# A graph MLP stage: four buffers each for the new x and its turned rows, and stores issued without waiting for each one

## What was changed

The new x (`x1`) and its turned rows (`x1nT`) get four buffers, one for each subtile of a block. GpSimd's stores count on two semaphores each, for even and odd subtiles; a store waits only for the last one on its own semaphore, and GpSimd no longer waits for a store that it has just issued. VectorE and ScalarE wait for the store of the same subtile of the block before. The turned store of a block's last subtile moves behind the first rows' store of the next block. At the end GpSimd waits for all stores.

```diff
-        x1 = [sb(f"x1_{k}", [P, DIM]) for k in range(2)]
+        x1 = [sb(f"x1_{k}", [P, DIM]) for k in range(CH)]
-        x1nT = [sb(f"x1nT{k}", [P, CH, P]) for k in range(2)]
+        x1nT = [sb(f"x1nT{k}", [P, CH, P]) for k in range(CH)]
...
@@ scalar: turned(b, n, s)
-                act.wait_ge(x1nT_free, b * CH + s + 1)
+                if b:
+                    act.wait_ge(x1nT_stored[s % 2], (b - 1) * 32 + (s // 2 + 1) * 16)
@@ vector: first_half(b, k, n, s)
-                dve.wait_ge(x1_free, b * CH + s + 1)
+                if b:
+                    dve.wait_ge(x1_stored[s % 2], (b - 1) * 32 + (s // 2 + 1) * 16)
@@ gpsimd
             def store_x1(b, n, s):
                 r = subtiles(n)[s]
                 pool.wait_ge(x1_ready, b * CH + (AHEAD + s + 1))
-                pool.dma_start(c.x1[bass.ds(b * BT + s * P, r), :], x1[s % 2][0:r, :]).then_inc(x1_stored, 16)
-                pool.wait_ge(x1_stored, b * (16 * CH) + 16 * (s + 1))
-                pool.sem_inc(x1_free, 1)
+                if b or s >= 2:
+                    pool.wait_ge(x1_stored[s % 2], b * 32 + s // 2 * 16)
+                pool.dma_start(c.x1[bass.ds(b * BT + s * P, r), :], x1[s][0:r, :]).then_inc(x1_stored[s % 2], 16)
 
             def store_x1nT(b, n, s):
                 r = subtiles(n)[s]
                 pool.wait_ge(x1nT_ready, b * CH + (AHEAD + s + 1))
+                if b or s >= 2:
+                    pool.wait_ge(x1nT_stored[s % 2], b * 32 + s // 2 * 16)
                 pool.dma_start(c.x1n[:, bass.ds(b * BT + s * P, r)].rearrange("(c p) t -> p c t", p=P),
-                               x1nT[s % 2][:, :, 0:r]).then_inc(x1nT_stored, 16)
-                pool.wait_ge(x1nT_stored, b * (16 * CH) + 16 * (s + 1))
-                pool.sem_inc(x1nT_free, 1)
+                               x1nT[s][:, :, 0:r]).then_inc(x1nT_stored[s % 2], 16)
 
             def body(b, k, n, after):
                 ns = len(subtiles(n))
                 for s in range(ns):
                     store_x1(b, n, s)
+                    if s == 0 and b:
+                        store_x1nT(b - 1, BT, CH - 1)
                     if s >= 1:
                         store_x1nT(b, n, s - 1)
-                store_x1nT(b, n, ns - 1)
+                if not after:
+                    store_x1nT(b, n, ns - 1)
...
+            for stored in (x1_stored, x1nT_stored):
+                pool.wait_ge(stored[0], FULL * 32 + 16)
+                pool.wait_ge(stored[1], FULL * 32)
```

More of the change, by code:

```diff
@@ L1670, in gnn_stage @@
         h_mm, hid_ready, h_hi_ready, h_ready = sem("h_mm"), sem("hid_ready"), sem("h_hi_ready"), sem("h_ready")
-        acc_mm, x1_ready, x1_stored, x1_free = sem("acc_mm"), sem("x1_ready"), sem("x1_stored"), sem("x1_free")
+        acc_mm, x1_ready, x1_stored = sem("acc_mm"), sem("x1_ready"), [sem(f"x1_stored{k}") for k in range(2)]
         raw1_ready, mv1_ready, std1_ready, rstd1_ready = sem("raw1_ready"), sem("mv1_ready"), sem("std1_ready"), sem("rstd1_ready")
         x1n_ready, x1n_turned, x1nT_ready = sem("x1n_ready"), sem("x1n_turned"), sem("x1nT_ready")
-        x1nT_free, x1nT_stored, parts_added = sem("x1nT_free"), sem("x1nT_stored"), sem("parts_added")
+        x1nT_stored, parts_added = [sem(f"x1nT_stored{k}") for k in range(2)], sem("parts_added")
         block = ctx.enter_context(nc.Block())
@@ L1811, in turned @@
                 act.wait_ge(x1n_turned, b * CH + (s + 1))
-                act.wait_ge(x1nT_free, b * CH + s + 1)
+                if b:
+                    act.wait_ge(x1nT_stored[s % 2], (b - 1) * 32 + (s // 2 + 1) * 16)
                 act.wait_ge(parts_added, b * CH + s)
                 for ch in range(CH):
-                    op = act.activation(x1nT[s % 2][:, ch, 0:r], turn_bank[s % 2][:, ch * P:ch * P + r], ACT.Copy,
+                    op = act.activation(x1nT[s][:, ch, 0:r], turn_bank[s % 2][:, ch * P:ch * P + r], ACT.Copy,
                                         accum_out=part[s % 2][:, ch:ch + 1])
@@ L1895, in first_half @@
                 dve.wait_ge(acc_mm, at)
-                dve.wait_ge(x1_free, b * CH + s + 1)
-                dve.tensor_tensor(x1[s % 2][0:r, :], acc[s % 2][0:r, :], base[k][0:r, s, :], ALU.add
+                if b:
+                    dve.wait_ge(x1_stored[s % 2], (b - 1) * 32 + (s // 2 + 1) * 16)
+                dve.tensor_tensor(x1[s][0:r, :], acc[s % 2][0:r, :], base[k][0:r, s, :], ALU.add
                                   ).then_inc(x1_ready, 1)
                 dve.wait_ge(x1_ready, at + AHEAD)
-                dve.bn_stats(raw1[0:r, :], x1[s % 2][0:r, :]).then_inc(raw1_ready, 1)
+                dve.bn_stats(raw1[0:r, :], x1[s][0:r, :]).then_inc(raw1_ready, 1)
                 dve.wait_ge(raw1_ready, at)
@@ L1910, in second_half @@
                 dve.wait_ge(x1n_turned, b * CH + s)
-                dve.tensor_scalar(x1n[0:r, :], x1[s % 2][0:r, :], mv1[0:r, 0:1], rstd1[0:r, :],
+                dve.tensor_scalar(x1n[0:r, :], x1[s][0:r, :], mv1[0:r, 0:1], rstd1[0:r, :],
                                   ALU.subtract, ALU.mult).then_inc(x1n_ready, 1)
@@ L1970, in _ @@
         def _(pool):
-            pool.sem_inc(x1_free, AHEAD)
-            pool.sem_inc(x1nT_free, AHEAD)
             def store_x1(b, n, s):
```

## The program it belongs to

```python
xn  = layernorm(x)
agg = segment_sum(edge_attr, dst) / max(count, 1)          # 6250 x 64
h   = relu(concat([xn, agg]) @ W1 + b1)                    # 6250 x 1024
x1  = x + xn + h @ W2 + b2 + mix(xn)                       # 6250 x 512: "the new x"
x1n = layernorm(x1)
e   = argmax(softmax(mean(x1n, axis=0) @ Wg + bg))         # one expert for all tokens
out = x1 + gate * (x1n @ We[e] + be[e])
```

## Where the time went without the edit

| | before |
|---|---|
| median of 3 runs | 2339.61 us (2339.5 to 2341.2) |
| profiled execution: time / span | 2349.22 us / 2347.5 us |
| granted TensorE clock, mean | 0.889 |
| busy in the span: PE / DVE / ACT / POOL | 1947.9 / 1221.4 / 562.2 / 1381.0 us |
| first and last new x (start) | 1748.2 us / 2158.8 us |
| issue to landing, median: rows / turned rows | 2.3 us / 3.5 us |

### Its profile

How to read it: one execution, slowest core, us unless ns; L and a number is a source line. 1 busy time by engine, 2 the same in 40 slices (tenths; PEclk the granted TensorE clock), 3 DMA queues, 4 the chain that set the end, 5 groups by cost and what they waited for, 6 DMA issues and landing times. The chain is left out here.

```text
span 2347.5 us, 31355 instructions
## 1 busy us (share of the span) xinstructions
PE 1947.9 (83%) x10775; PEld 1535.1 (65%) x10775; DVE 1221.4 (52%) x3855; ACT 562.2 (24%) x1314; POOL 1381.0 (59%) x948
## 2 busy tenths in 40 slices
PE   1899999999999997887378777777749898897598
PEld 1688888887888885443167666666637676675486
DVE  3533434544443342766356565645467666663475
ACT  1322223322222321111212212111123323332110
POOL 3688888888888886776568878878701111111100
PEclk9999999999999997667678888867869999998799
DMA  9677777877877777988879999998566465542684
GB/s 274 161 153 149 148 126 156 151 151 144 161 145 129 141 139 172 228 194 220 184 160 188 181 191 160 189 181 158 76 194 201 156 184 157 160 145 75 219 310 157
DMA packets 517818, 397.47 MB, mean 169 GB/s; under 512 B 349179, under 2 KB 386315, under 8 KB 517662
## 3 DMA queue, kind: packets, MB, share of 16 engines
q1 hardware_dynamic: 389870, 340.90, 51.4%
q0 software_dynamic: 127792, 54.60, 23.2%
HBM read 242.42 MB, written 152.96 MB: 168 GB/s over the span
## 5 line engine op out<-in xcount | busy, mean ns | idle before, releaser
L272 POOL DMA_INDIRECT table<-edge_sums,edge_row x831 | 1304.9, 1570 | 385.0 <-issue 262.9
L218 DVE SCALAR_TENSOR_TENSOR edge_sel<-edge_dst_all,edge_dst_f,upper 128x128 f32<-128x128 int16 x831 | 316.9, 438 | 105.7 <-PE edge_sum L230 96.9
L324 PE MATMUL pr_out_bank<-pr_norm_xT_hi,pr_w_hi 128*128 128x512 f32 (+1 forms) x832 | 329.7, 396 | 0.0
L230 PEld LDWEIGHTS edge_sum<-edge_attr,edge_sel 128*128 128x128 f32 x1662 | 229.9, 209 | 144.6 <-DVE edge_sel L218 114.5
L230 PE MATMUL edge_sum<-edge_attr,edge_sel 128*128 128x65 f32 x1662 | 244.4, 295 | 92.3 <-DVE edge_sel L218 88.3
L324 PE MATMUL pr_out_bank<-pr_norm_xT_lo,pr_w_hi 128*128 128x512 f32 (+1 forms) x832 | 320.6, 385 | 0.0
L324 PE MATMUL pr_out_bank<-pr_norm_xT_hi,pr_w_lo 128*128 128x512 f32 (+1 forms) x832 | 320.4, 385 | 0.0
L240 ACT ACTIVATE edge_sums<-edge_sum 128x260 f32<-128x260 f32 (+1 forms) x209 | 80.7, 386 | 621.4 <-PE edge_sum L230 467.1
L324 PEld LDWEIGHTS pr_out_bank<-pr_norm_xT_lo,pr_w_hi 128*128 128x128 f32 x832 | 156.7, 188 | 33.9
L324 PEld LDWEIGHTS pr_out_bank<-pr_norm_xT_hi,pr_w_lo 128*128 128x128 f32 x832 | 157.1, 189 | 29.6
L324 PEld LDWEIGHTS pr_out_bank<-pr_norm_xT_hi,pr_w_hi 128*128 128x128 f32 x832 | 157.1, 189 | 29.0
(11 more groups left out here) (201 smaller groups left out, 3295.7 us busy)
## 6 DMA issues: line engine op xcount, KB each, us to landing
edge_dst_all<-dst SPq DMA_DIRECT2D x103, 256.0 KB
edge_attr<-in_edge_attr SPq DMA_DIRECT2D x103, 256.0 KB
qk_T<-pr_stage SPq DMA_DIRECT2D x48, 512.0 KB
h_pre_T<-pr_stage SPq DMA_DIRECT2D x48, 512.0 KB
gn_pre<-h_pre_T SPq DMA_DIRECT2D x12, 2048.0 KB, 10.5
done<-qk_T SPq DMA_DIRECT2D x16, 1024.0 KB
table<-edge_sums,edge_row POOLq DMA_INDIRECT x831
pr_norm_x<-in_x SPq DMA_DIRECT2D x12, 1024.0 KB
```

Source lines behind the costliest of these rows:

```text
L218: op = dve.scalar_tensor_tensor(out=self.sel[q][0:rows, j, 0:rows], in0=self.dst_all[k][0:rows, t:t + m * (rows - 1) + 1:m], scalar=self.d ...
L230: mm = pe.matmul(self.p_sum[q][0:rows, j * ECOLS:(j + 1) * ECOLS], self.sel[q][0:rows, j, 0:rows], self.attr[k][0:rows, j0 + j, :], start= ...
L272: pool.indirect_dma_start(self.c.table[t], bass.IndirectOffsetOnAxis(ap=self.row[k][0:rows, j:j + 1], axis=0), self.sums[k][0:rows, j, :], ...
L324: mm = pe.matmul(out, a, c, start=first and i == 0, stop=last and i == n - 1)
```

## Timing with the edit

Change in run time: -3.2%.

| | before | after |
|---|---|---|
| median | 2340.4 us (2339.5 to 2341.65) | 2265.65 us (2260.14 to 2269.61) |
| ratio, 95% interval | | 0.9679 (0.9657 to 0.9700) |
| profiled execution: time / span | 2349.22 / 2347.5 us | 2265.34 / 2263.6 us |
| first to last new x (starts) | 1748.2 to 2158.8: 410.6 us | 1747.2 to 2088.8: 341.6 us |
| last new x to start of the expert stage | 22.0 us | 9.5 us |

By the medians the kernel is 74.75 us faster. The two traces differ by 83.9 us, mainly since the profiled execution of the kernel before took 8.8 us more than its median. Of these 83.9 us the MLP stage has 69.0 + 12.5 = 81.5 us; the stages ahead of it and behind it have 1.0 and 1.4 us.

The account below looks back on a forecast made before the run. The prediction took a ring of waits behind GpSimd's one-at-a-time stores to bound the stage, with TensorE next. Pauses 38, clock 2 and tail 12 us sum to 52 us, giving 2288 us, from 2274 to 2306.

Parts of the forecast that it names:

- What bounds the stage: In the MLP stage, waits and no engine hold the kernel; afterwards TensorE, busy 60.86 of 70 us, sets the pace.
- the ring of GpSimd's stores: In the MLP stage, GpSimd waits out each store (147.8 us), VectorE its buffer (90.4 us), TensorE normalised rows (43.3 us).
- Pauses: 38 us: In the MLP stage, about 38 of TensorE's 43.3 us of waiting come back; VectorE, 65% busy, keeps some.
- The clock: 2 us: On TensorE in the MLP stage, fewer pauses may lift the granted clock a little above 0.93, worth 2 us.
- The tail: 12 us: From the last new x to the expert stage, about 10 us in place of 22, so 12 us gained.
- The way that it gave to a slower kernel: On TensorE in the MLP stage: clock 0.70 instead of 0.93, kernel about 2385 us; chance of slower 0.03.

## Looking back

### Why the direction and the mechanism were right and the time was not

The main cause: before the change GpSimd's chain of stores set the pace of the MLP stage. For each subtile it issued the rows' store, waited for it to land, handed the buffer back, and did the same with the turned store. By the trace it spent 340.7 us of the stage waiting for landings: 147.8 us with the turned store ahead of the next rows, and three more waits.

```profile
POOL x1n_T L1984 <- DMA x_rows<-gn_x: 128.4, 35, 6.4
...
POOL x1n_T L1984 <- DMA x1n_T<-gn_x1nT: 41.4, 12, 5.8
POOL x_rows L1977 <- DMA x_rows<-gn_x: 23.1, 10, 2.3
```

With all of the change but its buffers, that is on the old two of each, the kernel took 2265.0 us beside 2332.9 us; with four buffers and nothing else it took 2331.9 us beside 2333.1 us. With all of the change, but GpSimd waiting out each store again, it took 2306.0 us beside the same 2332.9 us: some 41 us of the gain hang on these waits. The change took GpSimd out of the chain, and the stage then ran at TensorE's own pace: first to last new x went from 410.6 to 341.6 us, or from 8.6 to 7.1 us for a subtile.

The prediction was 2288 us (2274 to 2306), by three terms; 2265.65 us was measured, under its range.

- *What bounds the stage.* It named the ring of GpSimd's stores, VectorE's wait for a buffer and TensorE's wait for normalised rows, and TensorE as the next limit. This held: TensorE's wait for the rows to turn went from 43.3 to 2.5 us, and in 70 us in mid-stage it was busy for all 70.
- *Pauses: 38 us.* It expected these back from TensorE's 43.3 us of waiting for rows to turn, as VectorE, 65% busy and in order, would keep some. That wait gave 40.8 us and all pauses of the stage 44.4 us: VectorE kept next to nothing, though its busy share rose from 65% to 86% (60.03 of 70 us).
- *The clock: 2 us.* This is the step that failed. It took TensorE's busy time as fixed work and let the granted clock rise "a little above 0.93". The clock went to 1.00 and the same matmuls took 339.0 us in place of 363.6: 24.6 us. The row that it read had the price in it: 60.86 us of work at a clock of 0.93 are 56.6 us at 1.00, which is 4.3 us in 70 us, and some 25 us in the 410.6 us of the stage, an estimate from this row. After a pause of 3.50 us the matmuls of the kernel before start 0.43 us apart for some 5 us, at half the clock, and then 0.23 us apart. Behind each of the ten long pauses, of 2.6 to 3.7 us, the clock was 0.50 to 0.71 over the next 4 us, so these cost their length and then more; behind the shorter ones it was 1.00. The Trainium skill, "TensorE: Matmul & The Clock Gate", section "Wait — 56ns, not 53.3ns?", gives 426.7 ns between the starts of 512-column matmuls at 1.2 GHz, with which the trace agrees (0.43 us), and 215.7 ns at 2.4 GHz, where the trace has 0.23 us; the measured step decides.
- *The tail: 12 us.* From the last new x to the expert stage it expected 10 us in place of 22, without the queue of stores; it is 9.5 us, so 12.5 us were gained.

So the terms were 38 + 2 + 12 = 52 us, and the traces gave 44.4 + 24.6 + 12.5 = 81.5 us in the stage; by the medians the kernel gained 74.75 us, and which of the three holds the surplus of the trace is not shown. The way that it gave to a slower kernel, a clock of 0.70 under a busier TensorE, went the other way: without the pauses the clock was 1.00.

The lower clock was a consequence of the pauses and no separate cause. With four extra matmuls ahead of each turn the old kernel had a clock of 1.00 in this stage and 384.6 us of TensorE work, and took 2329.5 us beside 2332.9 us (ratio 0.9966 to 1.0003, which leaves room for up to 8 us). While GpSimd set the pace, neither the slow matmuls nor the extra ones were on the path; once it did not, the pace at the full clock is what the stage had to fall to. The better sum is the difference of the two paces, 410.6 less 341.6 us or 69 us over 48 subtiles, and the tail. The trace of before had TensorE's part of it: 363.6 us at a mean clock of 0.94 are 342 us at 1.00.

How little was needed was seen by two parts taken alone. Without the increments by which GpSimd hands buffers back, its waits and buffers as before, the kernel took 2311.5 us beside 2333.1 us. With the rows' stores in flight and each turned store waited out, it took 2263.1 us beside 2332.9 us, the full gain: GpSimd's chain needed only to fall below 7.1 us. On what one landing costs, the Trainium skill, "DMA: Bandwidth & Descriptors", section "Anatomy of one DMA — SWDGE (gpsimd) path", has a fixed cost of about 2.0 us and the bytes at 436 GB/s; for 256 KB that is an estimate of 2.6 us. The trace of before has medians of 2.3 us for the rows and 3.5 us for the turned rows, and these count here.

### What to carry to other kernels

Where an engine that issues stores waits out each of them, add up its chain for one unit of work (issue, landing, hand-back) and set it against the next engine's pace: here the gain was the difference of the two paces, and more buffers gave nothing while the chain stayed as long. Add the chain up from all its waits, and not from median landings: before, landings took 2.3 and 3.5 us in the median but up to 6.3 and 7.6 us, and 340.7 us of waits with 64.3 us of issuing are 8.3 us for each of 49 subtiles. Take the next engine's pace at the clock it will have when it no longer pauses: here 7.1 us a subtile, where its busy time of before promised 7.6 (363.6 / 48). Let consumers wait on the store's own semaphore, so that the issuing engine need not wait and hand on.

### What the runs showed of the hardware

An increment on GpSimd behind each waited-out store was dearer than it looks: its record is 17 ns, yet the step from the rows' store to the next issue was 2.85 us with it and 2.54 us without.

Stores in flight landed later, without harm: the rows' median from issue to landing went from 2.3 to 5.0 us, and the stage became 69.0 us shorter.
